# Second layer over eight banks, a float16 pair for its result, and centred scaling in the closing layer norm of a two-layer graph network

### What does this kernel compute?

```python
x = _layernorm(x + _L0_gnn_ref(x, adj, ...), axis=-1)   # eight Euler steps
x = _layernorm(x + _L1_gnn_ref(x, adj, ...), axis=-1)
agg = A_hat @ x                                          # in _L1_gnn_ref, x is (16, 512, 128)
x = agg.reshape(-1, d)
h = relu(_batchnorm(x @ W1.T + b1, g1, be1))             # 256 hidden
out = h @ W2.T + b2
out = _batchnorm(out, g2, be2)                           # over all 16 x 512 rows
```

### What was edited?

- The first batch norm's statistics over the first 12 batches are merged while the last group runs; the final merge reads those and the last four. The second batch norm does the same.
- The second layer is unrolled and goes through all eight banks. Its result is kept as a float16 pair: ScalarE writes the high half (`out_high`), VectorE the low half (`out_low`).
- The second batch norm's diagonal is the identity minus 1/128, times the gain, also a float16 pair. So the result arrives centred, in three float16 products instead of one in float32, and the closing norm only scales.
- The shift goes in by a product over 128 rows; its two-part diagonal serves the first three tiles directly.
- GpSimd adds the epsilon; the last two pairs are normed in parts, the last one in three, with the last tile's two halves in two banks.
- The early residuals of four tiles before the second layer are gone.

The diff, cut to its core (long runs of removed lines left out):

```diff
@@ -41,6 +41,7 @@
 L_SCALE = 2.0 ** 10
 C_SCALE = 2.0 ** 8
 W_SCALE = 2.0 ** 8
+G_SCALE = 2.0 ** 4
 def resnorm_kernel(nc, x, adj, alpha, w, d, fc_w, fc_b, W1, b1, g1, be1, W2, b2, g2, be2, out):
...
@@ -134,12 +136,9 @@
...
@@ -200,6 +199,13 @@
         diag_a = setup_view(T * P).rearrange("p (t m) -> p t m", t=T)
         diag_c = setup_view(T * P).rearrange("p (t m) -> p t m", t=T)
+        o_split = z_all[:, 0, :].bitcast(F16).rearrange("p (c h n) -> p c h n", c=PAIRS, h=2)
+        late = agg.rearrange("p b h n -> p (b h n)")
+        gain_diag, shift_diag = (late[:, a * P:(a + 2) * P].rearrange("p (h d) -> p h d", h=2) for a in (0, 2))
+        shift_rows = late[:, 4 * P:4 * P + N]
+        centred = late[:, 4 * P + N:6 * P + N].bitcast(F32)
...
@@ -321,12 +331,35 @@
...
+            sp.wait_ge(fin_act, PAIRS)
+            sp.dma_start(out_tiled[G - 1, T - 2], y_fin[:, PLACES - 1, 0]).then_inc(last_stored, 16)
+            sp.wait_ge(last_rows_ready, 1)
+            sp.dma_start(out_tiled[G - 1, T - 1][:, GB // 2:GB], y_fin[:, PLACES - 1, 1, GB // 2:GB]).then_inc(last_stored, 16)
             for q in range(PLACES):
...
         ROWS = 2 * GB
-        FIN_STEPS = [(q, (0, ROWS)) for q in range(PLACES - 1)] + [(PLACES - 1, (0, GB)), (PLACES - 1, (GB, ROWS))]
+        FIN_STEPS = [(p, (0, ROWS)) for p in range(PAIRS - 2)] + [
+            (PAIRS - 2, (0, GB)), (PAIRS - 2, (GB, ROWS)), (PAIRS - 1, (0, GB)), (PAIRS - 1, (GB, GB + 2)),
+            (PAIRS - 1, (GB + 2, ROWS))]
+        LATE_PAIRS = PAIRS - 2
+        EPS_OUT = EPS * (G_SCALE * X_SCALE) ** 2
+        FIN_DONE = {p: max(n for n, step in enumerate(FIN_STEPS) if step[0] == p) + 1 for p in range(PAIRS)}
+        def out_place(n, b):
+            k = HALF if n == TILES - 1 and b >= GB // 2 else (HALF + n) % NB
+            return banks[:, k, b * D:(b + 1) * D]
+        def out_banks(p):
+            a = (HALF + 2 * p) % NB
+            return banks[:, a:a + 2, :].rearrange("p b n -> p (b n)")
         @block.gpsimd
...
@@ -339,20 +372,17 @@
...
+            for n, (p, (a, e)) in enumerate(FIN_STEPS):
+                if p < LATE_PAIRS:
+                    pool.wait_ge(fin_mv, n + 1)
+                    pool.tensor_scalar(var[:, p % PLACES, a:e], mv[:, p % PLACES, a:e, 1], EPS_OUT, None,
+                                       ALU.add).then_inc(fin_var, 1)
+                    pool.wait_ge(fin_var, n + 1)
+                else:
+                    pool.wait_ge(late_var, n + 1 - LATE_PAIRS)
+                pool.tensor_tensor(rstd[:, p % PLACES, a:e], var[:, p % PLACES, a:e], half[:, a:e],
+                                   ALU.pow).then_inc(fin_rstd, 1)
...
@@ -506,65 +543,63 @@
             group(G - 1, False, True)
...
+            def relu(p, h, a, e):
+                return act.activation(y_full[:, p % 2, h, a:e], z_all[:, h, p * 2 * N + a:p * 2 * N + e], ACT.Relu,
                                       scale=bnw[:, 4, h:h + 1], bias=bnw[:, 5, h:h + 1])
...
+            def hidden(p):
+                if p >= 2:
+                    act.wait_ge(matmuls_done, U_OUT + 2 * (p - 2) + 2)
                 for h in range(HT):
...
+                    relu(p, h, 0, 2 * N).then_inc(y_full_ready, 2)
+            def out_high(p):
+                act.wait_ge(bank_read, U_OUT + 2 * p + 2)
+                act.activation(o_split[:, p, 0, :], out_banks(p), ACT.Copy, scale=X_SCALE / Z_SCALE).then_inc(o_hi, 1)
             act.wait_ge(act_read, ACT_SETUP + G * ACT_PER)
             act.wait_ge(affine_ready, 1)
             for b in range(2):
                 for h in range(HT):
...
+                    relu(0, h, b * N, (b + 1) * N).then_inc(y_full_ready, 1)
+            hidden(1)
+            for p in range(2, PAIRS):
+                hidden(p)
+                out_high(p - 2)
+            out_high(PAIRS - 2)
+            out_high(PAIRS - 1)
+            act.wait_ge(rows_in_psum, 1)
+            act.activation(shift_rows[0:2, :], banks[0:2, NB - 1, :], ACT.Copy).then_inc(rows_ready, 1)
+            def normalise(p, n):
+                j, b = n // GB, n % GB
+                return act.activation(y_fin[:, p % PLACES, j, b], out_place(2 * p + j, b), ACT.Copy,
+                                      scale=rstd[:, p % PLACES, n:n + 1])
+            for p in range(PAIRS - 1):
+                if p >= PLACES:
+                    act.wait_ge(stored[p % PLACES], 32)
+                act.wait_ge(fin_rstd, FIN_DONE[p])
                 for n in range(ROWS):
...
+                    ins = normalise(p, n)
                 ins.then_inc(fin_act, 1)
...
+            act.wait_ge(stored[PLACES - 1], 32)
+            act.wait_ge(fin_rstd, len(FIN_STEPS) - 2)
+            for n in range(GB):
+                ins = normalise(PAIRS - 1, n)
+            ins.then_inc(fin_act, 1)
+            act.wait_ge(fin_rstd, len(FIN_STEPS) - 1)
+            for n in range(GB, GB + 2):
+                ins = normalise(PAIRS - 1, n)
+            ins.then_inc(fin_act, 1)
+            act.wait_ge(fin_act, PAIRS + 1)
+            act.dma_start(out_tiled[G - 1, T - 1][:, 0:GB // 2], y_fin[:, PLACES - 1, 1, 0:GB // 2]).then_inc(last_stored, 16)
         @block.vector
         def _(dve):
...
@@ -750,14 +789,32 @@
                 dve.tensor_copy(bias[:, t, :], room(f"bias_{t}", K3 * D)).then_inc(bank_read, 1)
             for n, (gain, shift) in enumerate(((bn_in[:, 1, :], bn_in[:, 2, :]), (bn_in2[:, 1:2], bn_in2[:, 2:3]))):
-                for k, (v, scale) in enumerate(((gain, X_SCALE / Z_SCALE), (gain, X_SCALE), (shift, X_SCALE))):
...
+            def early_aggregate(parts, place):
+                k = len(parts)
+                for h, part in enumerate(parts):
+                    last = dve.bn_aggr(bnmv[:, h, :], part[:, 0:EARLY].rearrange("p b s -> p (b s)"))
+                step(last)
+                dve.memset(place[..., 3:4], float(EARLY * N))
+                dve.tensor_copy(place[..., 4:5], bnmv[:, 0:k, 0:1])
+                step(dve.tensor_scalar(place[..., 5:6], bnmv[:, 0:k, 1:2], float(EARLY * N), None, ALU.mult))
+            def aggregate(n, part):
+                return dve.bn_aggr(bnmv[:, n, :], part.rearrange("p b s -> p (b s)")[:, EARLY * 6 - 3:B * 6])
             def group(g, first, last):
                 u0 = g * PER + SETUP
...
@@ -848,83 +905,104 @@
...
+            def centre_of(bn, n, bias_in):
+                c2, c3 = (bnw[:, k, 0:n] for k in (2, 3))
+                dve.wait_ge(bn_mv, bn)
+                dve.tensor_scalar(bnw[:, 0, 0:n], bnmv[:, 0:n, 1], EPS * Z_SCALE ** 2, None, ALU.add).then_inc(bn_var, 1)
+                step(dve.scalar_tensor_tensor(c2, bnmv[:, 0:n, 0], 1.0 / Z_SCALE, bias_in, ALU.mult, ALU.add))
+                step(dve.tensor_tensor(c2, bias_in, c2, ALU.subtract))
+                step(dve.tensor_tensor(c3, c2, bn_const[:, bn - 1, 1, 0:n], ALU.mult))
                 dve.wait_ge(bn_rstd, bn)
...
+            def offset_of(bn, h):
+                return dve.scalar_tensor_tensor(bnw[:, 5, h:h + 1], bnw[:, 3, h:h + 1], bnw[:, 1, h:h + 1],
+                                                bn_const[:, bn - 1, 2, h:h + 1], ALU.mult, ALU.add)
             dve.wait_ge(bank_read, U_OUT)
             for h in range(HT):
...
+                last = aggregate(h, stats1[:, h])
+            last.then_inc(bn_mv, 1)
+            centre_of(1, HT, bn_in[:, 0, :])
+            dve.tensor_tensor(bnw[:, 4, :], bn_const[:, 0, 0, :], bnw[:, 1, :], ALU.mult)
+            for h in range(HT):
+                last = offset_of(1, h)
+            last.then_inc(affine_ready, 1)
+            def out_stats(n):
+                dve.wait_ge(matmuls_done, U_OUT + n + 1)
+                dve.bn_stats(stats2[:, n, :], banks[:, (HALF + n) % NB, :]).then_inc(bank_read, 1)
+            def out_low(p):
+                dve.wait_ge(o_hi, p + 1)
+                dve.scalar_tensor_tensor(o_split[:, p, 1, :], out_banks(p), X_SCALE / Z_SCALE, o_split[:, p, 0, :],
+                                         ALU.mult, ALU.subtract).then_inc(o_saved, 1)
+            dve.tensor_scalar(centred[:], ident[:], -1.0 / D, None, ALU.add)
+            dve.memset(shift_rows, 0.0)
+            for n in range(2):
+                out_stats(n)
+            for p in range(1, PAIRS - 1):
+                for n in (2 * p, 2 * p + 1):
+                    out_stats(n)
+                out_low(p - 1)
+                if 2 * p + 2 == EARLY:
+                    dve.wait_ge(bank_read, U_OUT + EARLY)
+                    early_aggregate([stats2[:, :, :]], stats2[:, EARLY - 1:EARLY])
+            out_stats(B - 2)
+            out_low(PAIRS - 2)
+            out_stats(B - 1)
             dve.wait_ge(bank_read, U_FIN)
...
+            aggregate(0, stats2[:, :, :]).then_inc(bn_mv, 1)
+            centre_of(2, 1, bn_in2[:, 0:1])
             gain2, shift2 = bnw[:, 4, 0:1], bnw[:, 5, 0:1]
+            dve.tensor_tensor(gain2, bn_const[:, 1, 0, 0:1], bnw[:, 1, 0:1], ALU.mult).then_inc(affine_ready, 1)
...
```

(263 more changed lines are left out.)

25 lines of the change are left out of this document (2 added, 23 removed).

### Where does the old version spend its time?

How to read it: one execution, slowest core, us unless ns; L and a number is a source line. 1 busy time by engine, 2 the same in 40 slices (tenths; PEclk the granted TensorE clock), 3 DMA queues, 4 the chain that set the end, 5 groups by cost and what they waited for, 6 DMA issues and landing times.

```text
span 439.0 us, 6135 instructions
## 1 busy us (share of the span) xinstructions
PE 424.4 (97%) x2108; PEld 217.1 (49%) x2108; DVE 254.1 (58%) x810; ACT 181.0 (41%) x341; POOL 56.9 (13%) x82
## 2 busy tenths in 40 slices
PE   6999999999999999999999999999999999999992
PEld 4555556544444555444446544444564443334771
DVE  5886646668562355659234558652455737334975
ACT  5433321223852101187221125832112376995494
POOL 1000000003500000070000005200000260000453
PEclk9999999999999999999999999999999999999997
DMA  8220000003080000206100003260000011000166
GB/s 228 47 51 1 1 1 0 2 0 96 1 191 1 0 1 1 77 20 161 32 0 0 0 0 96 90 101 0 0 0 0 0 46 50 0 0 1 28 174 183
DMA packets 35313, 18.47 MB, mean 42 GB/s; under 512 B 17231, under 2 KB 34270, under 8 KB 34782
## 3 DMA queue, kind: packets, MB, share of 16 engines
q1 hardware_dynamic: 34228, 17.70, 15.7%
q10 hardware_dynamic: 1066, 0.53, 0.4%
HBM read 5.64 MB, written 4.19 MB: 22 GB/s over the span
## 4 chain that ended last, share of the span: by engine, by line
PE 76%; issue 9%; DVE 9%; ACT 3%; POOL 1%; DVEq 0%; ACTq 0%; POOLq 0%
PE banks L937 21%; PE banks L939 21%; PE banks L938 21%; PE banks L1212 4%; PE banks L988 1%; DVE stats L821 1%; PE banks L1143 1%; PE banks L1216 1%; ACT s L482 1%; PE banks L1169 1%; DVE stats L844 1%; DVE feats L765 1%; DVE s L817 1%; DVE x_nodes L662 1%; POOL rstd L351 1%
## 5 line engine op out<-in xcount | busy, mean ns | idle before, releaser
L351 POOL TENSOR_TENSOR rstd<-var,half 128x4 f32<-128x4 f32 (+1 forms) x26 | 30.0, 1153 | 281.6 <-DVE var L831 268.3
L937 PE MATMUL banks<-coef,feats 128*128 128x384 f16 x192 | 62.7, 326 | 0.0
L939 PE MATMUL banks<-coef,feats 128*128 128x384 f16 x192 | 62.6, 326 | 0.0
L938 PE MATMUL banks<-coef,feats 128*128 128x384 f16 x192 | 62.6, 326 | 0.0
L765 DVE SCALAR_TENSOR_TENSOR feats<-banks,feats 128x512 f16<-128x512 f32 x40 | 26.6, 686 | 51.1 <-ACT feats L458 51.1
L789 DVE SCALAR_TENSOR_TENSOR s<-banks,bias 128x256 f32<-128x256 f32 x64 | 27.1, 424 | 40.5 <-PE banks L939 40.1
L937 PE MATMUL banks<-m_pow,x_nodes 128*128 128x512 f16 x128 | 48.6, 379 | 0.0
L938 PE MATMUL banks<-m_pow,x_nodes 128*128 128x512 f16 x128 | 48.6, 379 | 0.0
L939 PE MATMUL banks<-m_pow,x_nodes 128*128 128x512 f16 x128 | 48.6, 379 | 0.0
L468 ACT ACTIVATE s_x<-s 128x512 f16<-128x512 f32 x16 | 10.1, 630 | 85.9 <-DVE s L793 85.9
L458 ACT ACTIVATE feats<-banks 128x512 f16<-128x512 f32 x40 | 23.9, 597 | 50.9 <-PE banks L939 50.3
(11 more groups left out here) (193 smaller groups left out, 718.8 us busy)
## 6 DMA issues: line engine op xcount, KB each, us to landing
s<-in_x SPq DMA_DIRECT2D x16, 256.0 KB, 3.7
x_all<-s_x SPq DMA_DIRECT2D x4, 1024.0 KB, 5.4
out<-feats SPq DMA_DIRECT2D x14, 256.0 KB, 2.8
z_all<-in_adj SPq DMA_DIRECT2D x4, 256.0 KB, 3.7
out<-feats ACTq DMA_DIRECT2D x2, 256.0 KB, 3.1
z_all<-in_L_gnn_W SPq DMA_DIRECT2D x2, 128.0 KB, 4.0
z_all<-in_L_gnn_w SPq DMA_DIRECT2D x1, 64.0 KB, 2.0
z_all<-in_L_gnn_fc_in_w SPq DMA_DIRECT2D x1, 64.0 KB, 5.4
```

Of the source, the lines that this page charges most:

```text
L351: pool.tensor_tensor(rstd[:, q, a:e], var[:, q, a:e], half[:, a:e], ALU.pow).then_inc(rstd_ready, 1)
L937: pe.matmul(dst, sta[0], mov[0], start=first, stop=False)
L938: pe.matmul(dst, sta[0], mov[1], start=False, stop=False)
L939: return pe.matmul(dst, sta[1], mov[0], start=False, stop=last)
```

### How long did it take before?

| | us |
|---|---|
| median of three runs (lowest to highest) | 441.92 (441.76 to 441.98) |
| profiled execution, its own time | 441.06 |
| span of its trace | 439.0 |
| first-layer matmuls end; second layer's begin, end | 367.8; 372.28, 401.30 |
| closing tiles: first L1212, last L1216 ends | 404.49, 430.33 |
| first L555; last L925 ends | 412.09; 434.60 |

### What was expected?

The prediction took TensorE to bound the second layer and ScalarE the closing tiles, ending near 431.9 us. With a 4.0 us store the span came near 435.9, about 3.2 less; forecast 438.6 us, between 436.2 and 440.7.

### What happened to the run time?

New time over old: 0.982, so faster.

The changed kernel takes 434.12 us (433.46 to 434.61) against 441.84 of the kernel before in the same comparison: a ratio of 0.982, 95% interval 0.981 to 0.984, or 7.7 us less. The profiled execution took 433.46 us, its span is 431.5 us.

What follows compares the result with a forecast made beforehand.

Steps and rivals of the forecast that it cites:

- The bound of the closing stretch: Closing tiles: ScalarE becomes the bound at 0.352 us a row, 62 rows in 21.8 us, ending near 431.9.
- the hand-overs of 0.3 between the pairs: Closing tiles: some 0.3 us of hand-overs, added to ScalarE's 21.8 us for 62 rows.
- The tile: Closing tile on TensorE: from 1.75 us to 1.53 or less, with twelve float16 products at 0.67 instead of 0.89.
- The strongest way to a slower kernel: Closing tiles: twelve products at 0.11 us each, a tile 2.2 us, TensorE binds, about 447 us; slower had chance 0.09.
- The second layer: Second layer on TensorE: eight banks instead of waiting bring 29.02 us to 27.4, so 1.6 us go.
- The shorter merge of the first batch norm: First batch norm: its merge of 1.03 us shrinks to about a third, saving 0.6 to 0.7 us.
- The gap between the second layer and the closing tiles: Before the closing tiles: VectorE writes low halves, 1.2 us a pair, and reaches the last statistics late; 0.5 us net charged.
- The store at the end: Behind the last scaling: the store, half the size, takes about 4.0 instead of 4.4 us.

### Why the forecast had the right direction and less than half the size

The main cause of the 7.7 us is the closing stretch, from the first closing product to the last scaled row: 30.11 us before, 25.50 after, 4.61 of the span's 7.5. It is shorter because TensorE's closing tile fell from 1.75 to 1.31 us **and** ScalarE's row (one scaling of 128x128) from 0.35 to 0.26 us. The tile's gain has two halves: twelve float16 products, three for each of four batches, take 0.67 us where four in float32 took 0.89, and a shift product over 128 rows instead of 3 takes 0.1 us from the shift and 0.1 us from the residual behind it. Each piece was put back alone: a bias column for ScalarE's rows gave 436.02 us, the float32 products 436.62, a shift product over two rows 435.78, against 434.12. Each of them costs 1.7 to 2.5 us, and they do not add up, because whichever engine is the slowest sets the pace: with the bias column ScalarE at 2.8 us a pair of tiles, in the other two runs TensorE at 3.1, where the changed kernel's pairs come every 2.63. The kernel before, measured beside these runs, varied between 441.58 and 441.84, so their differences hold to some 0.3 us.

**The bound of the closing stretch (the step that failed).** The forecast let ScalarE become the bound of the closing tiles at 0.352 us a row, taken from rows that read a scale and a bias column. The change drops the bias column, since the result now arrives centred; a row then takes 0.263 us where rows stand back to back, and the 62 rows, forecast at 21.8 us without a break, kept ScalarE busy for 16.6. So ScalarE was not the bound: up to the sixth pair it idled 0.37 to 0.52 us before each, while TensorE worked without a gap and set the pace at two tiles, 2.63 us. The forecast summed to a span of 435.9 us, 4.4 too much, and 3.2 of these stand here: from the first scaled row to the last it took 18.9 us, not 22.1.

With a zero bias column put back they took 21.72 us without a break, which is the forecast's own number. With the function alone put back to identity and no bias column, eight rows stayed at 2.17 us and the time at 433.78. So the forecast's mechanism was the right one for a kernel with a bias, and the cost of the operand was its missed term. It was not the only one: with the zero bias the kernel took 436.02 us where 438.6 had been forecast. Its span of 433.9 us is 2.0 below the forecast's, as its closing products began 0.7 us earlier, ScalarE's first row another 0.4, the hand-overs of 0.3 between the pairs did not show, and the end behind the last row took 3.5 us instead of 4.0. The Trainium skill states in "ScalarE: Activation LUTs", section "What ACT_TABLE_LOAD costs", that each per-partition pointer operand adds about 93 ns to an activation; these runs agree, with 0.350 - 0.263 = 0.087 us.

**The tile (a term that was mis-sized).** The forecast put TensorE's closing tile at 1.53 us or less, with 0.67 for the twelve products, which is what they took; it left residual and shift at 0.54 and 0.32 us. They took 0.43 and 0.21. The number of rows (partitions) that the shift product sums over was the reason: on the kernel before, 128 rows alone brought the tile to 1.53 us and the time from 441.58 to 438.69 us; on the changed kernel, two rows brought 0.54 and 0.32 back. The trace of before held the hint: eight residual products one after another took 1.89 us, 0.24 each, while two of them behind a shift product took 0.54.

```profile
367.61 1.89 PE L1169 MATMUL banks<-x_all,ident 128*128 128x512 f16 x8
```

The Trainium skill says in "TensorEngine Tiling (Array Packing)", section "Key Properties", that a change of tiling mode drains TensorE. The 0.1 us that a product over few rows costs itself and the product behind it would fit that, but no run here shows that such a product changes the mode, or that a drain is what fills them: why few rows cost time stays open.

**Which engine alone would have paid.** Taking the bias column out of the kernel before saved 0.7 us (441.05 against 441.74), as TensorE kept its 3.5 us a pair. The 128-row shift alone saved 2.9 us in the kernel before, and then ScalarE's 0.351 us a row left no room. The strongest way to a slower kernel, that twelve short products with their own weights take 0.11 us each, did not come: 0.67 / 12 = 0.056 us. "TensorE: Matmul & The Clock Gate" of the Trainium skill, section "Back-to-back issue gap", states about 81 ns for a stream of weight loads and products of 128 columns and 56 ns for the lone gap; this stream, with a weight load for each, ran at the latter, and the measurement decides.

**The second layer.** Eight banks instead of four were to bring 1.6 us and brought 1.20 (29.02 to 27.82): from the fourth batch on the statistics follow each other about every 1.72 us, while the first batches still wait for the relu. This miss of 0.4 us made the kernel slower than forecast and the gap behind the layer made it faster, so the two cancelled in part, which was luck. The shorter merge of the first batch norm was sized rightly (1.03 to 0.41 us).

**The gap between the second layer and the closing tiles.** The forecast charged 0.5 us there, for VectorE's low halves of 1.2 us delaying the last statistics. They did not: the last statistics began 0.07 us behind TensorE's end, and the gap fell from 3.19 to 2.58 us. Without any low halves, in the kernel with float32 closing products, it was 2.55. The traces place most of the 0.61 us: the merge of the second batch norm takes 0.28 us where it took 0.59, and between the inverse root and the diagonal VectorE has two short steps instead of three, 0.20 us instead of 0.46. No run puts either back alone.

**The store at the end.** Forecast at 4.0 us from the last scaled row to the end of the span, measured 3.98.

### What carries over to other kernels?

When a change shortens one engine's stage, list the new price of every engine in that stage with the operands that the new instruction really reads, and take the largest; a price from rows with one more column operand named the wrong bound here. Look at the same instruction behind different neighbours: a product that is slower behind one particular kind of product points at a cost of the neighbour. A gain on an engine that is not the slowest (0.7 us here for cheaper rows alone) becomes worth 1.9 us once the other engine has moved too.

### What did the runs show of the hardware?

- A product that sums over 2 or 3 rows, between products over 128, cost TensorE 0.1 us more itself and 0.1 us more in the product behind it; zero rows up to 128 removed both, in two kernels, with float16 and with bfloat16. In the kernel before, four float32 products right behind the 3-row product took 1.09 us, and 0.89 once it was over 128 rows.
- A per-partition bias column costs ScalarE 0.087 us in each back-to-back scaling of 128x128 from PSUM (0.350 against 0.263), and identity without it costs the same as copy.
